# Head outputs of the full attention divided by GpSimd from reciprocals that a repeating transfer spreads, in place of a selection product and a VectorE multiply

### Which function is being tuned?

```python
s = jnp.einsum('bhtd,bhsd->bhts', q, k) / scale
m = jnp.max(s, axis=-1, keepdims=True)
e = jnp.exp(s - m)
num = jnp.einsum('bhts,bhsd->bhtd', e, v)
den = jnp.sum(e, axis=-1, keepdims=True) + EPS
out = (num / den).transpose(0, 2, 1, 3).reshape(B, T, H * D)
return out @ Wo.T + bo
```

### What does the change do?

For the first four runs of the chain, the reciprocals of a block go from `rdenf` to DRAM in the block's fourth following slot, and in the one after it come back into the block's chunk of `xc` with each head's row repeated on 8 partitions. GpSimd then multiplies `aT` by it in place (`div0` for the first chunk of a run, `div1` for its last). The `wo` product waits for GpSimd's count. `wo` and all steps behind it stand 8 ticks, two slots, later; the stores and loads of the next layer's operands one slot later. The last run keeps `sel` and has `wo` and what follows equally 8 ticks later in a table of ticks that, at that point, hold nothing else.

```diff
--- before.py
+++ after.py
@@ -73,6 +73,7 @@
         qf_dram = nc.dram_tensor("qf_dram", (KR, H, N), BF16).ap()
         kf_dram = nc.dram_tensor("kf_dram", (KR + 2, H, N), BF16).ap()
         m_dram = nc.dram_tensor("m_dram", (ALL_SLOTS // 2, 32, P), BF16).ap()
+        d_dram = nc.dram_tensor("d_dram", (7, H, 4, P), F32).ap()
         o_dram = nc.dram_tensor("o_dram", (8, H, 32, 4, P), F32).ap()
 
         bank = [ctx.enter_context(nc.psum_tensor(f"bank{i}", [P, 512], F32)) for i in range(2)]
@@ -210,6 +211,7 @@
         o_out = [sem(f"o_out{i}") for i in range(4)]
         o_in = [sem(f"o_in{i}") for i in range(4)]
         o_den, o_rden = sem("o_den"), sem("o_rden")
+        d_out, d_in, c_div = sem("d_out"), sem("d_in"), sem("c_div")
         rb_mm = sem("rb_mm")
         g0 = sem("g0")
         g0v = sem("g0v")
@@ -297,10 +299,10 @@
 
         ORDER = [(d, c) for b in range(B) for d in range(2) for c in (2 * b, 2 * b + 1)]
 
-        TICK = {"sel": 0, "wo": 3, "mean1": 6, "square1": 8, "var1": 12, "rstd1": 13, "norm1": 15, "logits": 19,
-                "onehot": 21, "exp": 22, "we0": 22, "we1": 23, "total": 24, "count": 25, "gate": 30, "add": 33,
-                "mean2": 40, "square2": 42, "var2": 47, "rstd2": 48, "norm2": 51, "k0": 53, "part_k0": 55,
-                "k1": 56, "part_k1": 58, "q0": 59, "part_q0": 61, "q1": 62, "part_q1": 64, "v0": 63, "v1": 64}
+        TICK = {"sel": 0, "div0": 0, "div1": 8, "wo": 11, "mean1": 14, "square1": 16, "var1": 20, "rstd1": 21,
+                "norm1": 23, "logits": 27, "onehot": 29, "exp": 30, "we0": 30, "we1": 31, "total": 32, "count": 33, "gate": 38,
+                "add": 41, "mean2": 48, "square2": 50, "var2": 55, "rstd2": 56, "norm2": 59, "k0": 61, "part_k0": 63, "k1": 64,
+                "part_k1": 66, "q0": 67, "part_q0": 69, "q1": 70, "part_q1": 72, "v0": 71, "v1": 72}
         M_STEPS = ("sel", "wo", "mean1", "var1", "norm1", "logits", "count", "gate", "mean2", "var2", "norm2",
                    "k0", "k1", "q0", "q1")
         S_STEPS = ("we0", "we1", "v0", "v1")
@@ -308,13 +310,17 @@
         LAST = RUNS - 1
         END = START[LAST] + TICK["add"] + 1
         FILL = {"sel": 26, "wo": 3, "mean1": 3, "var1": 6, "norm1": 4, "logits": 3, "gate": 8}
-        STORE, LOAD = 17, (21, 23, 25, 27)
+        STORE, LOAD = 18, (22, 24, 26, 28)
 
         def steps_at(tick):
 
             for r in range(RUNS):
                 for name in TICK:
                     if name == "we1" and len(RUN_CHUNKS[r]) == 1:
+                        continue
+                    if name in (("div0", "div1") if r == LAST else ("sel",)):
+                        continue
+                    if name == "div0" and len(RUN_CHUNKS[r]) == 1:
                         continue
                     if tick - START[r] == TICK[name] and (r < 2 or TICK[name] <= TICK["add"]):
                         yield r, name
@@ -485,6 +491,18 @@
                     at = 512 * (blk % 4)
                     sp.dma_start(aT[:, at:at + 512], o_dram[blk, :, 0:D, :, :].rearrange("h r c q -> h r (c q)")).then_inc(o_in[blk % 4], 16)
 
+                def sums_out(blk):
+                    sp.wait_ge(o_rden, blk + 1)
+                    sp.dma_start(d_dram[blk, :, :, :].rearrange("h c q -> c h q"), rdenf[:, blk % 4, :]).then_inc(d_out, 16)
+
+                def sums_spread(blk):
+                    sp.wait_ge(d_out, 16 * (blk + 1))
+                    if blk >= 4:
+                        sp.wait_ge(mx_read, m_index[(blk - 4) // 2, "norm2"] + 1)
+                    at = 512 * (blk % 4)
+                    sp.dma_start(xc[:, at:at + 512], d_dram[blk, :, :, :].rearrange("h c q -> h (c q)").unsqueeze(1)
+                                 .broadcast_to((H, D, 512))).then_inc(d_in, 16)
+
                 def store_parts(r, k, j):
                     if j == 0:
                         sp.wait_ge(c_third, 4 * r + 2 * k + 2)
@@ -531,6 +549,10 @@
                                 store_parts(r, (o - STORE) // 2, (o - STORE) % 2 * 3 + j)
                         if o in LOAD:
                             load_batch(r, LOAD.index(o))
+                    if i % H == 3 and i > H:
+                        sums_out(i // H - 1)
+                    if i % H == 4 and i > H:
+                        sums_spread(i // H - 1)
                     for r in (2, 3):
                         if i == START[r] // 4 + TICK["add"] // 4 + 2:
                             result_out(r)
@@ -653,6 +675,11 @@
                     recurrent()
 
             def chain(r, name):
+                if name in ("div0", "div1"):
+                    c, layer = RUN_CHUNKS[r][0 if name == "div0" else -1], RUN_LAYER[r]
+                    pool.wait_ge(o_in[c], 16 * layer)
+                    pool.wait_ge(d_in, 16 * (4 * (layer - 1) + c + 1))
+                    pool.tensor_tensor(xch(aT, c), xch(aT, c), xch(xc, c), ALU.mult).then_inc(c_div, 1)
                 if name in ("square1", "square2") and r != LAST:
                     pool.wait_ge(mx_read, m_index[r, "mean" + name[-1]] + 1)
                     for c in RUN_CHUNKS[r]:
@@ -1030,8 +1057,11 @@
                                 ins = mm(wide[:, k + j, P * g:P * g + P], sel[:, g, :], rdenf[:, blk % 4, :])
                     if name == "wo":
                         fill(r, FILL["wo"])
-                        pe.wait_ge(mx_read, m_index[r, "sel"] + 1)
+                        if r == LAST:
+                            pe.wait_ge(mx_read, m_index[r, "sel"] + 1)
                         for j, c in enumerate(chunks):
+                            if r != LAST:
+                                pe.wait_ge(c_div, 4 * (layer - 1) + c + 1)
                             ins = mm(wide[:, k + j, :], w("wo%d" % layer), xch(aT, c))
                     if name in ("mean1", "mean2"):
                         if name == "mean1":
```

### What did one profiled run look like?

One profiled execution on the slowest core, in us unless ns is written; L12 is line 12 of the kernel. 1 busy time (PEld: TensorE's weight loads), 2 busy tenths in 40 slices (PEclk: granted clock), 3 DMA queues, 4 the chain that ended last, 5 costly groups with the idle time before them and its releaser, 6 DMA issues.

```text
span 1067.4 us, 32392 instructions
## 1 busy us (share of the span) xinstructions
PE 973.9 (91%) x13373; PEld 442.7 (41%) x13373; DVE 835.3 (78%) x1035; ACT 726.8 (68%) x1469; POOL 165.6 (16%) x438
## 2 busy tenths in 40 slices
PE   6799999779786999999999999999999999999997
PEld 2445545433342234344444444444434444433443
DVE  4545745164854999999999899999989998998923
ACT  3613544348332499999777789977779986797880
POOL 8200101016300000000011220011231001100100
PEclk8789989879877999999999999999999999999999
DMA  3763432200008213220000015410003530010000
GB/s 108 199 196 87 108 88 76 63 1 1 1 11 261 61 48 76 63 46 19 27 14 15 13 55 151 93 27 13 13 24 108 122 73 13 13 39 27 13 28 24
DMA packets 60386, 64.47 MB, mean 60 GB/s; under 512 B 17424, under 2 KB 39184, under 8 KB 60112
## 3 DMA queue, kind: packets, MB, share of 16 engines
q1 hardware_dynamic: 60240, 62.40, 22.0%
HBM read 27.06 MB, written 35.32 MB: 58 GB/s over the span
## 4 chain that ended last, share of the span: by engine, by line
DVE 56%; PE 32%; issue 5%; DMA 3%; ACT 3%; SPq 1%; POOLq 0%; POOL 0%; DVEq 0%; ACTq 0%
DVE nmf L1676 47%; PE wide L692 22%; PE bank L692 10%; DVE xcsq L1447 1%; DVE xp L1447 1%; DMA x<-xT 1%; ACT scr L1206 1%; DVE xcsq L1456 1%; SPq L447 1%; DMA KQs<-mw_dram 1%; DVE res L1447 1%; ACT L1206 1%; DVE nmt L1615 1%; DVE big L1830 1%; DVE big L1447 0%
## 5 line engine op out<-in xcount | busy, mean ns | idle before, releaser
L1676 DVE TENSOR_REDUCE nmf<-wide 128x1 f32<-128x1024 f32 x512 | 589.4, 1207 | 16.4 <-PE wide L692 15.6
L1206 ACT ACTIVATE big<-wide 128x512 f32<-128x512 f32 x683 | 391.3, 601 | 82.5 <-PE wide L692 70.9
L692 PE MATMUL wide<-big,KQs 48*128 48x512 bf16 (+1 forms) x1376 | 348.9, 343 | 3.8 <-DVE nmf L1676 2.1
L692 PE MATMUL bank<-big,V 128*9 128x128 f32 x8192 | 320.2, 274 | 11.9
L692 PEld LDWEIGHTS bank<-big,V 128*9 128x9 f32 x8192 | 177.3, 90 | 232.3 <-ACT big L1206 194.8
L692 PE MATMUL wide<-KQs,big 50*128 50x512 bf16 (+1 forms) x1035 | 266.4, 323 | 0.0
L1206 ACT ACTIVATE big<-bank 128x512 f32<-128x512 f32 (+1 forms) x469 | 231.6, 514 | 39.5 <-PE bank L692 33.7
L692 PE MATMUL bank<-KQs,big 50*128 50x512 bf16 x341 | 130.6, 383 | 0.0
L1206 ACT ACTIVATE scr<-wide 128x380 f32<-128x380 f32 (+3 forms) x128 | 61.3, 487 | 84.3 <-PE wide L692 73.4
L621 POOL CAST nms<-nmf 128x4 bf16<-128x4 f32 x128 | 24.0, 188 | 587.0 <-DVE nmf L1676 587.0
L692 PEld LDWEIGHTS wide<-KQs,big 50*128 50x128 bf16 x1035 | 69.8, 94 | 102.8 <-issue 51.7
(11 more groups left out here) (214 smaller groups left out, 785.3 us busy)
## 6 DMA issues: line engine op xcount, KB each, us to landing
o_dram<-big SPq DMA_DIRECT2D x128, 64.0 KB
big<-kf_dram SPq DMA_DIRECT2D x32, 200.0 KB
kf_dram<-scr SPq DMA_DIRECT2D x24, 256.0 KB, 3.4
qf_dram<-scr SPq DMA_DIRECT2D x24, 256.0 KB, 3.8
KQs<-qf_dram SPq DMA_DIRECT2D x32, 192.0 KB
ow_dram<-scr SPq DMA_DIRECT2D x32, 142.5 KB
big<-kw_dram SPq DMA_DIRECT2D x16, 275.0 KB
kw_dram<-scr SPq DMA_DIRECT2D x12, 352.0 KB, 5.7
```

Source lines behind the costliest of these rows:

```text
L692: return nc.tensor.matmul(o, l, r, start=start, stop=stop, **kw)
L1206: return nc.scalar.activation(o, i, f, **kw)
L1676: nc.vector.tensor_reduce(nmf[:, i % 4, c:c + 1], wide[:, k:k + 2, :].rearrange("p g c -> p (g c)"), AX.X, ALU.max, negate=True).then_inc( ...
```

### How long did it take before?

| what | value |
|---|---|
| median of 3 runs | 1068.19 us (1066.82 to 1069.66) |
| profiled execution | 1069.15 us, span 1067.4 us |
| TensorE matmul (PE) | 973.9 us busy, 91% |
| VectorE (DVE) | 835.3 us, 78% |
| ScalarE (ACT) | 726.8 us, 68% |
| GpSimd (POOL) | 165.6 us, 16% |
| mean granted clock of TensorE | 0.953 |

### What did the forecast say?

VectorE's maxima and TensorE's products, both nearly full, were taken to bound the full attention. A gain of 5 to 6 us, less about 1 us for late transfers, gave net 4.8 us: 1063.4 us, range 1060.0 to 1067.5.

### Did it help?

Run time stayed within half a per cent, down by 0.32%.

The changed kernel took 1065.41 us against 1068.55 us, medians of 20 runs each. The ratio is 0.9968 with a 95% interval of 0.9956 to 0.998: faster by 3.4 us in 1068, and at least by 2.1. The forecast was 1063.4 us.

What follows compares the result with a forecast made beforehand.

Steps and rivals of the forecast that it cites:

- the main mechanism: Full attention, 520 to 600 us: VectorE and TensorE both above 90% busy, so taking work from both at once shortens the span.
- The removed work: First four runs of the chain: TensorE loses about 7.9 us, VectorE about 4.4 us; expected gain 5 to 6 us.
- The late transfer: Second spread of a run, behind the shift transfers: ready near 540.6, needed about 541 us; about 1 us taken off.
- the two slots of delay: Later steps of the chain: the delay moves only steps inside the stretch; the last run keeps the product, the tail stays.
- The way to the other side: Spread 2 to 3 us late each run, GpSimd holds the split, VectorE's transpose and TensorE stall: about 1073 us; slower 0.10.

### Why was the prediction right, and which terms of it were off?

The forecast was faster, 1063.4 us in a range of 1060.0 to 1067.5, a gain of 4.8 us; 1065.41 us was measured, 3.4 us under the kernel before by the ratio of 0.9968 (0.9956 to 0.998, which is 2.1 to 4.7 us). The direction and the main mechanism held, but the gain was just past the upper end of what was measured: one term was somewhat too small, one too small by more than half, and one cost was not in the sum at all.

**The main cause** of the gain is that the selection product and VectorE's multiply are gone from a stretch in which TensorE and VectorE are both nearly full. The slots that held them fell from 7.09, 7.08, 6.87 and 6.88 us to 5.57, 5.56, 5.32 and 5.32, which is 6.2 us (6.88 is from the kernel with the delay alone, since a fall of the clock disturbed that slot in the trace of before). With the division left out altogether the kernel took 1063.76 us; with only the delay, and the product kept, it took 1069.16 us, no faster than the kernel before, which took 1067.83 us in the same rounds. So neither the delay nor the new place of the chain is the gain.

**The removed work: forecast 5 to 6 us, measured 6.2.** For a run of two chunks the gain per run was 1.52 to 1.55 us, between VectorE's 1.22 us and TensorE's 2.27 us. The one-chunk run was the surprise. By its durations it should have given 0.69 to 1.13 us, and it gave 1.56: TensorE also stood idle for 1.26 us ahead of that product, waiting for VectorE's reciprocal, which had been computed just before (1.28 us in the trace of the kernel before). The forecast counted busy time, not the wait that went with it. That this wait is what the slot gave back beyond the product's own length is read from the trace; no run removed the wait alone.

**The late transfer: forecast 1 us, measured 2.5 us.** The forecast had the repeating transfer issued behind the two shift transfers, with under 1 us of margin. The place was right, the margin was none: GpSimd waited for the transfer 2.7 us in the first run and 3.2 us at worst, and in each of the four runs the slots with `wo` took longer than in the kernel without the division, by 0.2 to 1.3 us. Two parts were mis-sized. The multiply took 1.27 us, not the 1.04 us that was taken from GpSimd's squares, which read one tensor twice. An operation on two different tensors of this shape stood in the trace of before, an add:

```profile
L667 POOL TENSOR_TENSOR x<-x,xcsq 128x512 f32<-128x512 f32 x7 | 8.8, 1279 | 0.0
```

And in a run of two chunks the `wo` product of the first chunk, 1.1 us, needs only GpSimd's first multiply, which was long done, and covers part of the wait for the second: TensorE stood idle for 0.51 us there in the second run. The run of one chunk has nothing to cover it, and TensorE waited 1.84 us there; that slot grew by 1.3 us, half of the whole loss. With the transfer ahead of the pair the waits vanished and the kernel took 1062.57 us, the same to 0.2 us in the trace as with no division at all; the multiply and the transfers themselves cost nothing that these traces resolve.

**Not foreseen: moving the loads by one slot, up to 1.6 us.** The forecast took the two slots of delay as moving steps only. But the loads of the next layer's operands moved by one slot, from the even slots, where they are issued behind the pair of shift transfers, to the odd ones, just ahead of it. In the changed kernel the second shift transfer then went out 5.5 us behind the first, against 2.8 us for the same pair with the loads back, and TensorE waited in slots 92 and 98, 1.3 and 0.3 us. With stores and loads back in their old slots both waits were gone; that kernel took 1064.83 us, which the medians alone do not separate from 1065.41. The cost varies, 0.5 to 1.6 us in four traces of kernels with the moved loads, all of which stretched that pair to over 5 us.

The shift transfers wait on one another: the second is issued when the first, 8 KB, has landed. The Trainium skill, "DMA: Bandwidth & Descriptors", section "Anatomy of one DMA", puts the fixed part of a transfer at about 2.0 us whatever its size; it describes the path issued from GpSimd, and the trace agrees for 8 KB issued from SyncE with no loads ahead, 1.9 us until the dependent transfer goes out. The Trainium skill, on the same page in the section "Queues, rings and completion order", says that each DMA engine consumes its descriptors in ring order; the 5.5 us behind 784 KB of loads agree with that.

**The delay itself** was about even. Slots of the chain grew by 0.12 us here and 0.36 there as steps met other work, 1.0 us in all. Against that, the expert stage's gate step of the fourth run moved out of the slots that still hold maxima, where it had made a slot 5.95 us instead of 4.6, and the rest behind it grew by only 0.3 us.

**The sum.** From the second head's split of the shifts to the end, with the 1.3 us of each trace's fall of the clock taken out: 6.2 gained, 2.5 lost to the late transfer, 1.6 to the loads, 0.1 gained by the delay, 2.2 us net; the traces give 713.3 us before and 711.2 us after, 2.0 us. The measured gain of 3.4 us (2.1 to 4.7) is somewhat larger. The one trace of the changed kernel has the loads' cost at the high end of what was seen, which would account for it; that its other executions paid less is not shown.

**The way to the other side**, to 1073 us, was to be GpSimd held up by the late transfer, with the split of the shifts behind it and VectorE's transpose stalled by that. It did begin: in the second run the split came only when the multiply ended, and a slot grew to 4.91 us. But VectorE's transpose waited for the split 0.6 us in all, as much as in the kernel before; the wait that is new in that run is TensorE's for the multiply.

### What carries over to other kernels?

When work is moved to an idle engine, the new dependency is priced by where its transfer stands in the issuing queue, not by the engine's time: here the same transfer and the same 1.27 us multiply cost 2.5 us behind a round trip of 2 us, and nothing that could be measured ahead of it. When a table of slots is shifted, look at every bulk transfer for which small, latency-bound transfer it now stands ahead of; an odd shift swapped that order. And count for a removed step the idle time ahead of it as well: one product of 1.13 us, with 1.26 us of idle time ahead of it, gave back 1.56 us.

### What was not expected of the hardware?

A multiply of two different f32 tensors of 128x512 on GpSimd took 1.27 us and an add of two 1.27 us as well, a square of one tensor 1.04 us, all in the changed kernel. The transfer of 256 KB to the core in which each row of a 32 KB source is read 8 times landed in 3.3 us (median), as long as the one of 256 KB that reads each row once. And in two of six traces TensorE's granted clock fell to 0.51, 1.2 GHz, for 3 to 4 us in the midst of the stream, at 970 us in the kernel before and 796 us in the changed one, and it cost 1.3 us each time. Just ahead of it TensorE had been less busy than usual (1.10 of 2 us busy from 968 to 970, 4.40 of 5 us from 790 to 795), but the other traces have the same slots without a fall, so that isn't shown to be the cause.
